# A graph network's second layer: the summed products laid out with the input innermost

## The diff under test

The order of the two inner axes of `prod_b` is turned from (input, output) to (output, input), so the reduce over the input reads neighbouring elements; the columns of the weight matrix for these two blocks are transposed on the host to match. `prod_b` is laid out by group, tile, output, input, and `q` by half, kind of coefficient, tile and input. The `prod_a` products keep their layout and read `q` in the new one.

```diff
--- before.py
+++ after.py
@@ -113,10 +113,10 @@
         dst_x = sb("dst_x", [P, TILES])
         ef = sb("ef", [P, CHUNK])
         hid = sb("hid", [P, 2, 512])
-        q = sb("q", [P, 2, TILES, 48])
+        q = sb("q", [P, 2, 2, 6, 4, MUL])
         vsh = sb("vsh", [P, TILES, MUL, 3])
         prod_a = sb("prod_a", [P, 2, TILES, 128])
-        prod_b = sb("prod_b", [P, 2, 4, 4, 64])
+        prod_b = sb("prod_b", [P, 2, 4, 4, MUL, MUL])
         msg_b = sb("msg_b", [P, 2, TILES, MW])
         ident = sb("ident", [P, P])
         split_s = sb("split_s", [P, 2, GROUPS, GROUP * FEAT], BF16)
@@ -148,7 +148,7 @@
 
         dst_i, src_i, src_p, src_b, src_r = (acc_a[:, k * T_ALL:(k + 1) * T_ALL].bitcast(I32) for k in range(5))
 
-        flat_b = prod_b[:, :, :, :, :].rearrange("p h t g k -> p (h t g k)")
+        flat_b = prod_b[:, :, :, :, :, :].rearrange("p h g t o i -> p (h g t o i)")
 
         dst_c = flat_b[0:CHUNKS // 2, 0:2 * CHUNK].bitcast(I32).rearrange("q (s e) -> q s e", s=2)
         keys = flat_b[:, 0:RING * P].bitcast(I32).rearrange("p (j e) -> p j e", e=P)
@@ -175,7 +175,7 @@
         bound = flat_xc[:, after_split:after_split + 2 * CHUNKS].rearrange("p (k c) -> p k c", k=2)
         assert after_split + 2 * CHUNKS <= NR * FEAT
         low_i = acc_a[:, 5 * T_ALL:5 * T_ALL + CHUNKS].bitcast(I32)
-        flat_q = q[:, :, :, :].rearrange("p b t k -> p (b t k)")
+        flat_q = q[:, :, :, :, :, :].rearrange("p b h g t i -> p (b h g t i)")
         early_g = flat_q[:, 0:TILES * (FEAT + 1)].rearrange("p (t f) -> p t f", f=FEAT + 1)
 
         later_w = 2 * CHUNKS
@@ -555,8 +555,11 @@
                 act.wait_ge(sh_in[j], 16 * (i + 1))
                 wait(act, weights_used, 2 * c - 2)
                 for t in range(TILES):
-                    act.activation(q[:, j % 2, t, 8:40], g[:, j, t, 0:FEAT], ACT.Copy, scale=sh[:, j, t, 0:1])
-                act.activation(q[:, j % 2, :, 40:48], g[:, j, :, 0:MUL], ACT.Copy).then_inc(coefs_ready, 1)
+                    act.activation(q[:, j % 2, t // 4, 1:5, t % 4, :],
+                                   g[:, j, t, 0:FEAT].rearrange("p (g i) -> p g i", i=MUL), ACT.Copy,
+                                   scale=sh[:, j, t, 0:1])
+                act.activation(q[:, j % 2, :, 5, :, :],
+                               g[:, j, :, 0:MUL].rearrange("p (h t) i -> p h t i", h=2), ACT.Copy).then_inc(coefs_ready, 1)
 
             def after(i, j, n):
                 return i + (j + n) // RING, (j + n) % RING
@@ -1133,7 +1136,8 @@
                                   sh[:, j, :, None, 1:4].to_broadcast([P, TILES, MUL, 3]),
                                   ALU.mult).then_inc(vsh_ready, 1)
                 dve.wait_ge(vsh_ready, c + 1)
-                dve.tensor_reduce(q[:, b, :, 0:MUL], vsh[:, :, :, :], AX, ALU.add).then_inc(d_ready, 1)
+                dve.tensor_reduce(q[:, b, :, 0, :, :], vsh[:, :, :, :].rearrange("p (h t) i m -> p h t i m", h=2),
+                                  AX, ALU.add).then_inc(d_ready, 1)
 
             onehot2_ready = sem("onehot2_ready")
 
@@ -1142,28 +1146,27 @@
                 k = 2 * c + h
                 b = j % 2
                 w = w_ps[h]
-                qt = q[:, b, 4 * h:4 * h + 4, :]
+                qt = q[:, b, h, :, :, :]
+                here = prod_b[:, h, :, :, :, :]
                 dve.wait_ge(weights_ready, k + 1)
                 dve.tensor_tensor(
-                    prod_b[:, h, :, 0:3, :].rearrange("p t m (i o) -> p t m i o", o=MUL),
-                    w[:, :, 128:192].rearrange("p t (i o) -> p t i o", o=MUL)[:, :, None, :, :].to_broadcast([P, 4, 3, MUL, MUL]),
-                    qt[:, :, 16:40].rearrange("p t (m i) -> p t m i", m=3)[:, :, :, :, None].to_broadcast([P, 4, 3, MUL, MUL]),
-                    ALU.mult)
+                    here[:, 0:3, :, :, :].rearrange("p m t o i -> p m t (o i)"),
+                    w[:, None, :, 128:192].to_broadcast([P, 3, 4, MUL * MUL]),
+                    qt[:, 2:5, :, None, :].to_broadcast([P, 3, 4, MUL, MUL]), ALU.mult)
                 dve.tensor_tensor(
-                    prod_b[:, h, :, 3, :].rearrange("p t (i o) -> p t i o", o=MUL),
-                    w[:, :, 192:256].rearrange("p t (i o) -> p t i o", o=MUL),
-                    qt[:, :, 40:48, None].to_broadcast([P, 4, MUL, MUL]), ALU.mult).then_inc(prodb_ready, 1)
+                    here[:, 3, :, :, :],
+                    w[:, :, 192:256].rearrange("p t (o i) -> p t o i", i=MUL),
+                    qt[:, 5, :, None, :].to_broadcast([P, 4, MUL, MUL]), ALU.mult).then_inc(prodb_ready, 1)
                 if h == 0:
                     dve.wait_ge(d_ready, c + 1)
                 dve.tensor_tensor(
-                    prod_a[:, b, 4 * h:4 * h + 4, :].rearrange("p t (k o) -> p t k o", o=MUL),
-                    w[:, :, 0:128].rearrange("p t (k o) -> p t k o", o=MUL),
-                    qt[:, :, 0:16, None].to_broadcast([P, 4, 16, MUL]), ALU.mult).then_inc(weights_used, 1)
+                    prod_a[:, b, 4 * h:4 * h + 4, :].rearrange("p t (g i o) -> p g t i o", g=2, o=MUL),
+                    w[:, :, 0:128].rearrange("p t (g i o) -> p g t i o", g=2, o=MUL),
+                    qt[:, 0:2, :, :, None].to_broadcast([P, 2, 4, MUL, MUL]), ALU.mult).then_inc(weights_used, 1)
                 dve.wait_ge(prodb_ready, k + 1)
                 dve.tensor_reduce(
-                    msg_b[:, b, 4 * h:4 * h + 4, 0:32].rearrange("p t (g o) -> p t g o", o=MUL),
-                    prod_b[:, h, :, :, :].rearrange("p t g (i o) -> p t g o i", o=MUL),
-                    AX, ALU.add).then_inc(reduced, 1)
+                    msg_b[:, b, 4 * h:4 * h + 4, 0:32].rearrange("p t (g o) -> p g t o", o=MUL),
+                    here, AX, ALU.add).then_inc(reduced, 1)
 
             def finish_messages(c, j):
 
@@ -1267,6 +1270,8 @@
     mm = MUL * MUL
     w2 = np.concatenate([np.asarray(L1_gnn_W2), np.asarray(L1_gnn_b2)[None, :]])
     w2 = np.concatenate([w2[:, 3 * mm:], w2[:, :mm], w2[:, 2 * mm:3 * mm], w2[:, mm:2 * mm]], axis=1)
+    w2 = np.concatenate([w2[:, :2 * mm], w2[:, 2 * mm:].reshape(HID + 1, 2, MUL, MUL).transpose(0, 1, 3, 2).reshape(
+        HID + 1, 2 * mm)], axis=1)
     skip = np.zeros((FEAT, FEAT), np.float32)
     skip[:MUL, :MUL] = L1_gnn_si_w0
     for m in range(3):
```

## The program it belongs to

```python
def _L1_gnn_ref(node_attr, edge_index, edge_sh, edge_feat, W1, b1, W2, b2, si_w0, si_w1):
    h = jax.nn.relu(edge_feat @ W1 + b1)
    w = (h @ W2 + b2).reshape(e, 4, MUL, MUL)          # MUL = 8, edge by edge
    w_000, w_011, w_101, w_110 = (w[:, 0], w[:, 1], w[:, 2], w[:, 3])
    s = node_attr[:, :MUL]
    v = node_attr[:, MUL:].reshape(n, MUL, 3)
    s_e, v_e = s[src], v[src]
    sh0, sh1 = edge_sh[:, 0], edge_sh[:, 1:4]
    m0 = ALPHA * (jnp.einsum('ei,eio->eo', s_e * sh0[:, None], w_000) + C110 * jnp.einsum('eim,em,eio->eo', v_e, sh1, w_110))
    m1 = ALPHA * (jnp.einsum('ei,em,eio->eom', s_e, sh1, w_011) + jnp.einsum('eim,eio->eom', v_e * sh0[:, None, None], w_101))
    out0 = segment_sum(m0, dst) + SI_SCALE * (s @ si_w0)
    out1 = segment_sum(m1, dst) + SI_SCALE * jnp.einsum('nim,io->nom', v, si_w1)
    return jnp.concatenate([out0, out1.reshape(n, MUL * 3)], axis=-1)

h = jnp.maximum(_layernorm(x), 0.0)
x = x + _L0_gnn_ref(h, src, dst, L0_gnn_weight, L0_gnn_bias)   # normalised sum over edges, x 32x32
h = jnp.maximum(_layernorm(x), 0.0)
x = x + _L1_gnn_ref(h, edge_index, ...)
```

## The kernel as it stood

| | |
|---|---|
| time, median of 3 runs | 6119.65 us (6092.11 to 6154.62) |
| the profiled execution | 6124.9 us, span 6123.1 us |
| busy: TensorE / VectorE / GpSimd / ScalarE | 3757.2 / 3191.7 / 3120.2 / 740.1 us |
| reduce of the products (L1163), 416 times | 827.7 us, 1990 ns each |
| products into `prod_b` (L1147), 416 times | 395.4 us, 951 ns each |
| weights (L726), 3328 matmuls | 1100.3 us |
| gathers (L431), 2960 | 2863.2 us busy, 2857.9 us idle before them |

### Profiler output for the unedited kernel

How to read it: one execution, slowest core, us unless ns; L and a number is a source line. 1 busy time by engine, 2 the same in 40 slices (tenths; PEclk the granted TensorE clock), 3 DMA queues, 4 the chain that set the end, 5 groups by cost and what they waited for, 6 DMA issues and landing times.

```text
span 6123.1 us, 73975 instructions
## 1 busy us (share of the span) xinstructions
PE 3757.2 (61%) x19374; PEld 2503.6 (41%) x19375; DVE 3191.7 (52%) x6094; ACT 740.1 (12%) x2428; POOL 3120.2 (51%) x3222
## 2 busy tenths in 40 slices
PE   0046233333555565666666887787777786787878
PEld 0035232232222232332344555455555554555555
DVE  2069333232443343433446666666666766666676
ACT  0000000000000000000022222222222222222222
POOL 7710555555444544455445555555555555545553
PEclk9999655555777777777768777777787877878787
DMA  2100111111000100011111111111111111111110
GB/s 41 17 3 11 37 30 27 27 30 27 15 15 14 15 15 15 15 15 16 16 17 19 19 20 20 20 20 19 20 20 21 21 21 20 21 19 20 21 21 14
DMA packets 237528, 120.99 MB, mean 20 GB/s; under 512 B 148944, under 2 KB 224785, under 8 KB 237393
## 3 DMA queue, kind: packets, MB, share of 16 engines
q0 software_dynamic: 102912, 52.90, 6.7%
q1 hardware_dynamic: 123241, 48.20, 3.4%
q10 hardware_dynamic: 11344, 19.53, 1.0%
HBM read 115.44 MB, written 4.92 MB: 20 GB/s over the span
## 4 chain that ended last, share of the span: by engine, by line
PE 34%; another core or an unknown queue 31%; issue 15%; DVE 13%; DVEq 5%; ACT 2%; ACTq 0%
PE ps L726 12%; PE ps L607 9%; PE ps L714 6%; PE ps L641 3%; DVE acc_b L855 3%; PE ps L629 2%; DVE prod_a L959 2%; DVEq L923 2%; DVE prod_a L968 1%; DVEq L922 1%; PE ps L673 1%; ACT q L558 1%; PE ps L760 1%; PE ps L762 1%
## 5 line engine op out<-in xcount | busy, mean ns | idle before, releaser
L431 POOL DMA_INDIRECT g<-table,idx x2960 | 2863.2, 967 | 2857.9 <-issue 887.1
L726 PE MATMUL ps<-w_s,hid 128*128 128x256 f32 x3328 | 1100.3, 483 | 322.3 <-ACT hid L546 235.3
L726 PEld LDWEIGHTS ps<-w_s,hid 128*128 128x128 f32 x3328 | 759.6, 240 | 886.3 <-issue 450.5
L918 DVE TENSOR_TENSOR acc_a<-acc_a,ps 33x68 f32 (+1 forms) x416 | 91.1, 219 | 1592.2 <-remote 1354.6
L1163 DVE TENSOR_REDUCE msg_b<-prod_b 128x128 f32<-128x1024 f32 x416 | 827.7, 1990 | 0.0
L641 PE MATMUL ps<-split_s,prod_a 128*128 128x512 bf16 x1568 | 575.7, 453 | 131.9 <-DVE prod_a L959 90.5
L1147 DVE TENSOR_TENSOR prod_b<-ps,q 128x768 f32<-128x768 f32 x416 | 395.4, 951 | 336.4 <-remote 286.6
L714 PE MATMUL ps<-ef,w_s 32*64 32x512 f32 x832 | 541.5, 731 | 41.3 <-issue 38.6
L546 ACT ACTIVATE hid<-ps,b_s 64x512 f32<-64x512 f32 x416 | 283.2, 681 | 2332.6 <-remote 1276.0
L607 PE MATMUL ps<-onehot,g 128*33 128x68 f32 x2816 | 274.2, 270 | 357.5 <-issue 200.2
L607 PEld LDWEIGHTS ps<-onehot,prod_a 128*128 128x128 f32 x3328 | 446.1, 209 | 77.0 <-issue 61.6
(11 more groups left out here) (127 smaller groups left out, 2947.9 us busy)
## 6 DMA issues: line engine op xcount, KB each, us to landing
g<-table,idx POOLq DMA_INDIRECT x2960
ef<-edge_t SPq DMA_DIRECT2D x208, 128.0 KB
ef<-src_rows ACTq DMA_DIRECT2D x31, 512.0 KB
prod_b<-src_rows SPq DMA_DIRECT2D x112, 64.0 KB
idx<-src_chunks SPq DMA_DIRECT2D x416, 4.0 KB
g<-x_rows,idx POOLq DMA_INDIRECT x256
sh<-sh_chunks SPq DMA_DIRECT2D x208, 16.0 KB
table<-hn ACTq DMA_DIRECT2D x5, 320.0 KB, 3.5
```

Of the source, the lines that this page charges most:

```text
L431: pool.indirect_dma_start(out=g[:, j, t, 0:FEAT], out_offset=None, in_=table, in_offset=bass.IndirectOffsetOnAxis(ap=idx[:, j, t:t + 1], a ...
L726: mm = pe.matmul(w_ps[h][:, t, :], hid[:, h, P * t:P * t + P], w2_s[:, :], start=True, stop=True)
```

## On the chip

The kernel needs nearly the same time, 0.36% more.

The changed kernel takes 6144.18 us (median of 40 runs, 6110.86 to 6177.77) against 6121.95 us for the kernel before (40 runs). The ratio is 1.0036, 95% interval 1.0022 to 1.0051. The forecast was 6010 us.

A forecast was written before the change was run, and what follows sets the result against it. No engine was taken to fill layer 1; a chain through VectorE's message, index load and gathers gave 1.5 us a pass, other chunks 0.6: 52 x 2.1 = about 110 us off 6120, so 6010 us, range 5870 to 6110.

The forecast's parts named there:

- The cost of the reduce: VectorE's reduce in layer 1, reading neighbours, falls from 1988 to about 1215 ns, 0.77 us off each of 416 reduces.
- Products and coefficients cost the same: VectorE's products write and read as many elements as before and stay; extra cost there or in ScalarE's writes only if slower.
- How much of the saving is on the path: Of 320 us saved on VectorE in layer 1, 2.1 us in each of 52 passes counts, about 110 us.
- a chain from one stall: After a long stall, VectorE's two reduces, finished message, index load, then GpSimd's gathers: 1.5 us goes in each pass.
- 0.6 us elsewhere: Credit per pass for the other three chunks together, where TensorE and the gathers are nearly as slow as VectorE.
- The way to the other side that was named: VectorE arrives earlier only to stall longer, and products or ScalarE's coefficient writes cost 0.1 us each: about 6150 us.

## Looking back

### Why the forecast was wrong

**The cost of the reduce: right.** Reading neighbours instead of every eighth element was estimated to bring it from 1988 to 1215 ns. It measured 1209 ns. The estimate drew one line through a small reduce and a product, two different operations, and that it came within 6 ns is luck in part. The Trainium skill, in "SBUF — State Buffer", section "Door 1: The DMA port swizzle", has a rule behind it: consecutive accesses to one 16-byte line run at full rate, and each step to a new line costs more. The old reduce stepped 32 bytes at a time, and its 1.94 ns an element against 1.18 (1209 for 1024) agrees in direction.

**Products and coefficients cost the same: right.** 951 and 953 ns; ScalarE's 1664 writes 372.8 and 372.9 us. That the layout was not to blame was tested by itself: with the old layout kept and only half of the inputs reduced, VectorE was busy 385 us less and the kernel was 0.35% slower, the same as with the change.

**How much of the saving is on the path: wrong.** The forecast read a chain from one stall: VectorE works without a gap to the finished message, which lets the index load go, which lets GpSimd gather after 13.30 us of idleness. It credited 1.5 us of this and 0.6 us elsewhere to each pass of four chunks, 110 us in all. Nothing arrived; the kernel is 22 us slower. The chain was real in that stretch but does not set the pace. GpSimd waited no less for its index loads, 682.4 us between 3200 and 6000 us where it had been 660.8, and with the index loads left out altogether the changed kernel did not get faster, it took 6212.52 us against 6144.18. A gap-free stretch after a stall shows what an engine does once it is let go; it does not show that finishing it sooner moves the next stall.

**The main cause.** Layer 1 goes at the pace of GpSimd's gathers together with stalls of TensorE, VectorE and ScalarE that come while GpSimd gathers without a break. The reduces gave VectorE 325 us; its busy time fell by 311 us and its idle time grew by 346 us, of which 230 us between 3200 and 6000 us are waits that the profile ties to nothing in the program (644.1 to 874.3 us). Two runs show that the gathers make these waits. With half of the gathers left out of layer 1 the kernel before took 5140.71 us, VectorE was busy 951 us in 1000, and this kind of wait fell to 0.3 us. And with all gathers kept but a pause after every fourth, so that GpSimd had some 700 us more to do, both kernels took 4% less, 5934.16 and 5927.49 us against 6179.06 us for the kernel before on the same chip, and no such wait was left on VectorE. So it is how the gathers are spaced that matters, not only their sum. Whether it is the length of an unbroken run or the rate over some tens of us, these runs do not separate: the pauses change both.

**The way to the other side that was named** was close to what happened: VectorE arrives earlier only to stall longer. It was priced at 6150 us, with a cost of 0.1 us in the products or coefficient writes added that never showed, so that it came within 6 us of the measured time is luck in part. The stalling alone took it all.

**What the reduce is worth elsewhere.** With half of the gathers the faster reduce gained 34 us of its 325, since TensorE was then busy 980 and 993 us in 1000. With a pause after every fourth gather it gained 6.7 us, 0.1% (5934.16 and 5927.49 us; the slowest of the four runs with the faster reduce, 5928.86, lies below the fastest of the four without, 5930.61): GpSimd set the pace at 13.6 us a chunk, and VectorE's idle time before its first use of a chunk's gathered rows grew from 291.4 to 418.0 us in 1000. In no state of this kernel was VectorE alone the bound.

**What stays open.** First, why the time grew and did not just stay. The run with half the inputs reduced repeats the 0.35%, so it comes with VectorE's shorter time. That other engines reach their stalls sooner, as the slower run without index loads suggests, is argued and not shown.

Second, what the stalled engines lack. The stalls follow a step of their own. Of the 66 stalls of VectorE over 3 us in the kernel before, 3200 to 5000 us, 49 end within 5 us after a run of gathers (breaks under 2 us counted in), and 35 of these end, to 0.5 us, 1.42 us times the number of its gathers after the run began: 11.4 us for 8, 22.8 for 16, 34.2 for 24. GpSimd issues a gather in 1.25 us, so this looks like a backlog that is worked off more slowly than it is made; that is a reading of the timeline and no run tests it. TensorE gets out one matmul in 1.4 or 2.8 us in the middle of a row that waits for nothing, at which the profile says "issue"; that looks like instructions that arrive late. The Trainium skill, in "Runtime: NRT & Kernel Launch", section "Instruction fetch mechanics", says that a taken branch to a target outside the loaded pages has to wait for a DMA that fetches them. In this loop TensorE has an inner loop and VectorE a condition in every chunk. But the profile counts 31 packets of instructions in the whole execution and none between 3300 and 6000 us, so it shows no such fetch in the loop; no run here shows that this is the cause. Nor does one show whether it is the issuing on GpSimd or the transfers themselves that hold the others up.

### What to carry to other kernels

Before crediting a faster engine, look at what that engine waits for over a long stretch, not at one busy chain: between 3200 and 6000 us VectorE had 644 us of waits with no releaser in the program against 34 us for TensorE's weights, so time taken off its work had nowhere to go but into those waits. Several engines idle at once beside a burst (a run of gathers that GpSimd issues back to back), where the profile gives as reason "remote" (no releaser in the program) or "issue" (no wait that it can see), are a limit of their own; a pause between gathers is a cheap test of it, and here it was worth 4%, though GpSimd had more to do. Save on the engine whose work the waits follow.

### What the hardware showed that was not expected

- While GpSimd issues gathers back to back (1.25 us each), TensorE can fall to one small matmul in 1.4 to 2.8 us, and VectorE and ScalarE stand still for up to 16.5 and 20.9 us at a time. In the first 5 us of such a run VectorE is idle 4 to 5%; after 15 us it is idle for two thirds of the time or more.
- Adding two pauses of 1.7 us a chunk to GpSimd, whose gathers are on the path, made the kernel 4% faster (6179.06 to 5934.16 us on one chip).
- A reduce of float32 that reads every eighth element costs 1.94 to 1.98 ns an element; reading neighbours it costs 1.18, fixed cost included.
- With half of the gathers left out the granted clock of TensorE was 0.95 between 3200 and 4200 us, where the kernel before has 0.78. Idle stretches cost it twice. In the kernel before the clock fell from 1.00 (2.4 GHz) to 0.50 (1.2 GHz) at 4484.3 us, while TensorE stood idle for 3.21 us, and was back at 1.00 from 4511.6. The same eight matmuls, first at 0.50 and then at 1.00:

```profile
4507.44 3.78 PE L726 MATMUL ps<-w_s,hid 128*128 128x256 f32 x8
...
4512.34 1.99 PE L726 MATMUL ps<-w_s,hid 128*128 128x256 f32 x8
```
